# CIN tower on one core: one tiling mode, row sums on ScalarE, first tiles through a second queue, stores behind the tiles, a new GpSimd share in three steps

## Chip, cores and metric

The kernel runs on one core of one Trainium2 chip. The metric is the device time of one execution in microseconds (us). The kernel before takes 621.8 us, the median of three runs (620.63 to 622.19).

## What is computed

A recommender tower for 1024 examples, all in f32. Cut to what matters:

```python
e  = stack([tbl_f[ids[:, f]] for f in range(32)])      # 1024 x 32 fields x 16 numbers, gathered
x0 = xk = e
for W in (W0, W1, W2):                                 # 32x32x64, 32x64x64, 32x64x64
    xk = relu(einsum('bmd,bhd,mhk->bkd', x0, xk, W))   # all pairs of rows, contracted to 64 maps
    outs.append(sum(xk, axis=2))                       # sum over the 16 numbers
h = concat([*outs, dense_ctx], axis=1)                 # 1024 x 208
y = relu(relu(h @ W_top1 + b1) @ W_top2 + b2) @ W_top3 # 208 -> 512 -> 256 -> 1
```

## The kernel before

The 1024 examples are cut into 18 steps, of 16, 16, 32 and then fifteen times 64 examples (`ROWS_OF`). A step has three layers, 0 to 2. In a full step the moving data are 1024 columns, an example and one of its 16 numbers each, handled as two halves of 512.

Where the data come from: GpSimd gathers a step's rows of the tables with indirect DMAs into `emb` (`gather`, L302; 16 of them for a full step). SyncE's queue then writes them to a scratch in HBM (`store_rows`, L242, two DMAs) and reads them back in two forms: `x0g` (`load_x0g`, L249) and 16 tiles of `x0bc` (`load_tiles`, L267), in each of which 128 partitions hold shifted and repeated rows of x0. There are 24 slots for tiles, so a tile waits until the product that read its slot is done (`wait_free`).

What is done with them: in layers 1 and 2 each of the 16 tiles is multiplied by the layer's input (`x1` or `x2`), and TensorE contracts the products with the weights into one of two PSUM banks `y` (`contract`, L535: two matmuls of 64 columns of weights each, one for each half). VectorE makes 13 of the 16 products of a layer, two tiles at a time (`product`, L346), and GpSimd three (`layer`, L313); in the last two steps GpSimd takes 5 and 4 (`POOL_OF`). Layer 0 has a square and four products, two groups of two tiles, whose other operand is `x0g`, placed in PSUM by ScalarE.

ScalarE runs a fixed list in each step s: `place_x0g(s+1)` (L413, waits for the load of x0g), `square(s+1)`, `finish(s,1)`, `finish(s+1,0)`, pieces of the MLP, `finish(s,2)`. `finish` (L429) waits for TensorE, spreads the ReLU of the bank into PSUM for VectorE (four ACTIVATEs, L437), writes it to SBUF as `relu` (L449) and copies it to `x1_sb` or `x2_sb` for GpSimd (four, L454). For layer 2 it is instead 32 small ACTIVATEs of 16 columns, each with a sum (L444). The sums of layers 0 and 1 are made by VectorE (`sums`, L378, one reduction each, L383).

VectorE runs in step s: layer 1 of s, layer 0 of s+1, the sums of layer 0, layer 2 of s, the sums of layer 1. TensorE has the same order of layers. GpSimd runs layer 1 and layer 2 of s and issues between its products the gathers of step s+2 (`GATHERS_AFTER`: 1, 1, 8 behind the products of layer 1 and 1, 1, 4 behind those of layer 2). The gathers of steps 0 to 4 are issued at the start.

The examples go through the MLP in five chunks (steps 0-5, 6-9, 10-13, 14-16, 17). TensorE takes a piece of a chunk between the layers of a step (`mlp`, L582): two first pieces, two second ones, a third; ScalarE adds biases and stores `y` (`take`, L494). The last chunk is done at the end (`last_chunk`). `AHEAD` says, for the first four steps, ahead of which tile SyncE stores the next step's rows and loads its x0g; later steps do it behind the 16th.

Of the kernel before, what the change touches and what calls it, by code (L numbers as in the profile page):

```python
# [11 lines left out]
P = 128  # L12
# [35 lines left out]
POOL_OF = {0: (0, 0), 1: (0, 0), 2: (0, 0), STEPS - 2: (5, 4), STEPS - 1: (5, 4)}  # L48
POOL_COUNT = [POOL_OF.get(s, (3, 3)) for s in range(STEPS)]
POOL_BEFORE = {0: [], 3: [2, 3, 5], 4: [2, 3, 4, 5], 5: [2, 3, 4, 5, 5]}  # L50
GATHERS_AFTER = {1: [1, 1, 8], 2: [1, 1, 4]}
# [4 lines left out]
AHEAD = {0: (8, 12), 1: (6, 8), 2: (8, 12), 3: (8, 12)}  # L56
# [78 lines left out]
PIECES_OF_CHUNK = H1_TILES + H2_TILES + 1  # L135


def taken_before(s):

    return sum(2 if piece in (FIRST_A, FIRST_B) else 1 for i in range(s) for _, piece in PIECES.get(i, []))  # L140


def summed2_after(s):

    return FIRST_ROW[min(s + 1, LAST)] // 2 + (1 if s == LAST else 0)


def copies_after(s, l):

    return 4 * sum(1 for i in range(s + 1) if pool_tiles(i, l + 1))  # L150
# [6 lines left out]
def cin_tower_kernel(nc, table, ids, id_offset, dense_t, w0_a, w0_b, w0_sq, w1, w2,  # L157
                     wt1_a, wt1_b, bt1, wt2, bt2, wt3, x0_rows, out):
    with ExitStack() as ctx:
# [24 lines left out]
        relu = sb("relu", [P, 3, HALF])  # L184
        z = sb("z", [P, 3, BATCH // 2])
# [7 lines left out]
        y_sb = sb("y_sb", [1, CHUNK_B])  # L193
# [34 lines left out]
        summed = [sem(f"summed{l}") for l in range(3)]  # L228
# [3 lines left out]
        mlp_act = sem("mlp_act")  # L232
        stored = sem("stored")

        def y_bank(x):
            return y_ps[NUMBER[x] % 2]

# [3 lines left out]
        def _(sp):  # L241
# [25 lines left out]
            def load_tiles(s):  # L267
                store_at, load_at = AHEAD.get(s, (TILES, TILES))
                for j in range(TILES + 1):
# [10 lines left out]
                    rows = x0_rows[SHIFT[j]:SHIFT[j] + FIELDS, columns(s)].unsqueeze(1).to_broadcast(  # L280
                        [FIELDS, QUART, width(s)])
                    sp.dma_start(x0bc[:, slot(s, j), 0:width(s)], rows).then_inc(bc_in[s % 2][j // GROUP], 16)  # L282
# [15 lines left out]
            sp.wait_ge(stored, 16 * len(CHUNKS))  # L298

        @block.gpsimd  # L300
        def _(pool):
            def gather(s, a, b):  # L302
# [10 lines left out]
            def layer(s, l, x):  # L313
                if not pool_tiles(s, l):
                    return
                gathers = GATHERS_AFTER[l]
                done = 0 if l == 1 else sum(GATHERS_AFTER[1])
# [27 lines left out]
        def _(dve):  # L345
# [19 lines left out]
            def layer(s, l, x):  # L365
                for g, group in enumerate(groups_of(s, l)):
# [11 lines left out]
            def sums(s, l):  # L378
                if l == 2:
                    dve.wait_ge(relu_done[2], summed2_after(LAST))  # L380
                else:
                    dve.wait_ge(relu_done[l], s + 1)
                dve.tensor_reduce(z[:, l, FIRST_ROW[s] // 2:FIRST_ROW[s + 1] // 2],  # L383
                                  relu[:, l, 0:half(s)].rearrange("p (b d) -> p b d", d=DIM), AX_X,
                                  ALU.add).then_inc(summed[l], 1)

            def last_input():
                dve.wait_ge(summed[2], 1)
# [12 lines left out]
            for s in range(STEPS):  # L401
# [10 lines left out]
        def _(act):  # L412
            def place_x0g(s):  # L413
# [15 lines left out]
            def finish(s, l, x=None, x_sb=None):  # L429
# [54 lines left out]
            def output(c, signal, ps):  # L484
                n, first = CHUNK_ROWS[c], FIRST_ROW[CHUNKS[c][0]]
                act.wait_ge(mlp_mm, SIGNALS_OF_CHUNK * c + signal)
                if c > 0:

                    act.wait_ge(stored, 16 * c)
                act.activation(y_sb[:, 0:n], ps, ACT.Copy).then_inc(mlp_act, 1)  # L490
                act.wait_ge(mlp_act, PIECES_OF_CHUNK * (c + 1))
                act.dma_start(out[first:first + n, :].rearrange("b o -> o b"), y_sb[:, 0:n]).then_inc(stored, 16)

            def take(c, piece):  # L494
# [7 lines left out]
                else:  # L502
                    output(c, piece + 1, x0g_ps[0:1, 1, 0:n])
# [191 lines left out]
```

## Time and profile before

| | us |
|---|---|
| median of 3 runs | 621.8 |
| the profiled execution, its time | 623.85 |
| its span, first to last instruction | 622.1 |
| busy: PE 571.8, DVE 557.2, POOL 473.8, ACT 309.4 | |
| mean granted TensorE clock | 0.992 of full speed |

PE is TensorE, DVE VectorE, ACT ScalarE, POOL GpSimd, SP SyncE. The busy time of an engine leaves out its waits, and that of POOL also the 0.16 to 0.30 us that lie between a gather and the instruction ahead of it. A matmul's end is modelled, so that PE looks busy where short waits lie between matmuls. 622.1 us lie between the first and the last instruction, the other 1.75 us around them.

### The profile page before, as it was taken

To read this page: it belongs to the slowest core of one execution; us is meant where nothing else is said; L and a number is where in the kernel's file an instruction comes from. 1 tells how busy PE (TensorE), PEld (TensorE's weight loads), DVE (VectorE), ACT (ScalarE), POOL (GpSimd) and SP (SyncE) were. 2 spreads that over 40 slices of the span, in tenths; PEclk is the share of its full clock that TensorE was granted. 3 is DMA by queue.
4 is the path that set the end of the run, shared out by engine and by line. 5 is a ranking of instruction groups with operands and counts; after the bars stand their busy time and mean duration, and the time that the engine had idled before them with its cause. 6 is when DMAs were issued, how large, how long until landed. Compare 5 with 4: busy or idle time off the path is not lost.

```text
span 622.1 us, 8542 instructions
## 1 busy us (share of the span) xinstructions
PE 571.8 (92%) x2844; PEld 213.9 (34%) x2844; DVE 557.2 (90%) x367; ACT 309.4 (50%) x1373; POOL 473.8 (76%) x358
## 2 busy tenths in 40 slices
PE   0679779989999999999999999999999999999997
PEld 0545223323323333333333333333333333333344
DVE  0479899989999999999999998999999999979590
ACT  0233435454557737454555747354555747453442
POOL 6777148989888887879888888879888887948460
PEclk9998999999999999999999999999999999999997
DMA  4779998587785867687785858687886868587000
GB/s 110 195 209 279 331 346 290 213 308 274 270 311 195 301 208 282 235 309 274 284 303 207 300 203 286 222 307 273 299 293 207 285 217 300 201 303 271 1 1 0
DMA packets 58198, 150.93 MB, mean 243 GB/s; under 512 B 10822, under 2 KB 22730, under 8 KB 58154
## 3 DMA queue, kind: packets, MB, share of 16 engines
q1 hardware_dynamic: 49952, 148.27, 66.4%
q0 software_dynamic: 8192, 2.11, 2.9%
q8 instruction: 22, 0.36, 0.2%
q14 instruction: 22, 0.18, 0.1%
q10 hardware_dynamic: 10, 0.00, 0.0%
HBM read 147.20 MB, written 3.15 MB: 242 GB/s over the span
## 4 chain that ended last, share of the span: by engine, by line
PE 33%; DVE 33%; DMA 19%; issue 8%; SPq 3%; POOL 3%; ACT 1%; DVEq 0%; POOLq 0%
DVE prod L355 31%; PE y_ps L537 29%; DMA x0bc<-x_rows 18%; SPq L282 2%; DVE z L383 2%; PE x0g_ps L598 2%; POOL pool_prod L324 2%; POOL emb L309 1%; DMA emb<-table,row_sb 1%; DMA x_rows<-emb 1%; PE x0g_ps L621 1%; PE x0g_ps L603 1%; SPq L246 0%; ACT x_ps L437 0%; DMA off_sb<-id_offset 0%
## 5 line engine op out<-in xcount | busy, mean ns | idle before, releaser
L355 DVE TENSOR_TENSOR prod<-x0bc,x_ps 128x2048 f32<-128x2048 f32 (+3 forms) x290 | 466.4, 1681 | 15.9 <-ACT x_ps L437 10.6
L537 PE MATMUL y_ps<-prod,w_sb 128*64 128x512 f32 (+2 forms) x1920 | 393.0, 545 | 15.4 <-DVE prod L355 14.8
L309 POOL DMA_INDIRECT emb<-table,row_sb x256 | 244.7, 956 | 66.3 <-issue 63.5
L324 POOL TENSOR_TENSOR pool_prod<-x0bc,x_sb 128x1024 f32<-128x1024 f32 x96 | 228.2, 2383 | 62.0 <-ACT x_sb L454 34.8
L537 PEld LDWEIGHTS y_ps<-prod,w_sb 128*64 128x64 f32 x1920 | 133.2, 140 | 251.7 <-issue 204.1
L444 ACT ACTIVATE relu<-y_ps 128x16 f32<-128x16 f32 x480 | 79.6, 291 | 118.0 <-PE y_ps L537 118.0
L437 ACT ACTIVATE x_ps<-y_ps 64x512 f32<-64x512 f32 (+2 forms) x144 | 75.3, 523 | 94.4 <-PE y_ps L537 91.4
L537 PE MATMUL y_ps<-pool_prod,w_sb 128*64 128x512 f32 x384 | 98.8, 594 | 4.0 <-POOL pool_prod L324 4.0
L355 DVE TENSOR_TENSOR prod<-x0bc,x0g_ps 128x2048 f32<-128x2048 f32 (+2 forms) x36 | 73.5, 2050 | 24.9 <-DMA x0bc<-x_rows 18.9
L444 ACT ACTIVATION_READ_ACCUMULATOR relu<-y_ps 128x1 f32 x480 | 79.8, 317 | 0.0
L454 ACT ACTIVATE x_sb<-relu 64x512 f32<-64x512 f32 x120 | 75.4, 629 | 3.2
L537 PE MATMUL y_ps<-prod,w0s_sb 128*64 128x512 f32 (+2 forms) x288 | 61.5, 562 | 10.5 <-DVE prod L355 10.4
L537 PEld LDWEIGHTS y_ps<-pool_prod,w_sb 128*64 128x64 f32 x384 | 26.7, 137 | 60.0 <-issue 46.1
L421 ACT ACTIVATE x0g_ps<-x0g 128x1024 f32<-128x1024 f32 (+2 forms) x18 | 16.8, 933 | 58.9 <-DMA x0g<-x_rows 58.8
L537 PEld LDWEIGHTS y_ps<-prod,w0s_sb 128*64 128x64 f32 x288 | 19.7, 141 | 49.7 <-issue 25.0
L537 PE MATMUL y_ps<-squares,wsq_sb 128*64 128x512 f32 (+2 forms) x72 | 17.1, 554 | 17.0 <-ACT squares L427 17.0
L383 DVE TENSOR_REDUCE z<-relu 128x32 f32<-128x512 f32 (+2 forms) x37 | 23.1, 624 | 7.4 <-ACT relu L449 7.4
L449 ACT ACTIVATE relu<-y_ps 128x512 f32<-128x512 f32 (+2 forms) x37 | 20.4, 551 | 4.6 <-PE y_ps L537 3.7
L427 ACT ACTIVATE squares<-x0g 128x1024 f32<-128x1024 f32 (+2 forms) x18 | 17.0, 946 | 0.0
L598 PE MATMUL x0g_ps<-h,wt_sb 128*128 128x256 f32 (+1 forms) x64 | 14.6, 376 | 0.0
L537 PEld LDWEIGHTS y_ps<-squares,wsq_sb 128*64 128x64 f32 x72 | 5.1, 141 | 25.1 <-issue 25.0
L598 PEld LDWEIGHTS x0g_ps<-h,wt_sb 128*128 128x128 f32 x64 | 11.3, 190 | 5.8 <-issue 4.1
(34 smaller groups left out, 75.8 us busy)
## 6 DMA issues: line engine op xcount, KB each, us to landing
x0bc<-x_rows SPq DMA_DIRECT2D x240, 512.0 KB
x0g<-x_rows SPq DMA_DIRECT2D x15, 512.0 KB
emb<-table,row_sb POOLq DMA_INDIRECT x256
x0bc<-x_rows SPq DMA_DIRECT2D x32, 128.0 KB
x0bc<-x_rows SPq DMA_DIRECT2D x16, 256.0 KB
x_rows<-emb SPq DMA_DIRECT2D x15, 128.0 KB
w_sb<-w SPq DMA_DIRECT2D x2, 512.0 KB, 4.6
x_rows<-emb SPq DMA_DIRECT2D x16, 64.0 KB
```

The source lines that it names most:

```text
L309: pool.indirect_dma_start(emb[:, turn, DIM * n:DIM * (n + 1)], None, table, bass.IndirectOffsetOnAxis(row_sb[:, at:at + 1], 0)).then_inc(g ...
L324: pool.tensor_tensor(pool_prod[:, n % POOL_RING, 0:width(s)], x0bc[:, slot(s, j), 0:width(s)], x[:, 0:width(s)], ALU.mult).then_inc(pool_p ...
L355: made = dve.tensor_tensor(out, left, right, ALU.mult)
L383: dve.tensor_reduce(z[:, l, FIRST_ROW[s] // 2:FIRST_ROW[s + 1] // 2], relu[:, l, 0:half(s)].rearrange("p (b d) -> p b d", d=DIM), AX_X, AL ...
L421: act.activation(x0g_ps[:, :, 0:half(s)], x0g[:, 0:width(s)].rearrange("p (h c) -> p h c", h=2), ACT.Copy).then_inc(x0g_placed, 1)
L427: act.activation(squares[:, 0:width(s)], x0g[:, 0:width(s)], ACT.Square).then_inc(squared, 1)
L437: act.activation(x[MAPS * copy:MAPS * (copy + 1), h, 0:half(s)], ps[MAPS * h:MAPS * (h + 1), 0:half(s)], ACT.Relu).then_inc(spread_done[l], 1)
L444: act.activation(relu[:, l, cols], ps[:, cols], ACT.Relu, accum_out=z[:, l, at:at + 1]).then_inc(relu_done[l], 1)
L449: act.activation(relu[:, l, 0:half(s)], ps[:, 0:half(s)], ACT.Relu).then_inc(relu_done[l], 1)
L454: act.activation(x_sb[MAPS * copy:MAPS * (copy + 1), half(s) * h:half(s) * (h + 1)], relu[MAPS * h:MAPS * (h + 1), l, 0:half(s)], ACT.Copy ...
L537: made = pe.matmul(ps[MAPS * h:MAPS * (h + 1), 0:half(s)], w, moving[:, half(s) * h:half(s) * (h + 1)], start=first, stop=final)
L598: made = pe.matmul(x0g_ps[:, j, 0:n], wt2_sb[:, k, P * j:P * (j + 1)], h1[:, k, 0:n], start=k == 0, stop=k == H1_TILES - 1)
```

## The change

- **Tiling.** All matmuls of the MLP use 64 columns of weights, as the layers do: each of 128 becomes two (`by_halves`). The third piece has the roles swapped: h2 is the stationary operand, W_top3 the moving one, of one column, and y comes out as a column of 128 partitions, stored by one or two DMAs.
- **Sums.** Those of layers 0 and 1 go from one reduction on VectorE to 32 ACTIVATEs with an accumulator on ScalarE (`sums`, from `relu` to a buffer `spare` that nobody reads). VectorE keeps the two of the last step. Semaphores are raised by the last instruction of such a series alone.
- **First tiles.** Tiles 4, 5 and 10 to 13 of step 0 are loaded through ScalarE's queue.
- **Stores.** `AHEAD` has entries for steps 0 and 1 alone; in steps 2 and 3 the stores of the next rows and the load of its x0g come behind the 16 tiles.
- **GpSimd.** In steps 3 to 5 it makes two products of layer 1 instead of three (VectorE 14 instead of 13), and the gathers lie otherwise: 0, 5 and 1, 1, 9 in step 3; 0, 6 and 1, 1, 8 in steps 4 and 5.

```diff
-POOL_OF = {0: (0, 0), 1: (0, 0), 2: (0, 0), STEPS - 2: (5, 4), STEPS - 1: (5, 4)}
+POOL_OF = {0: (0, 0), 1: (0, 0), 2: (0, 0), 3: (2, 3), 4: (2, 3), 5: (2, 3), STEPS - 2: (5, 4), STEPS - 1: (5, 4)}
...
-GATHERS_AFTER = {1: [1, 1, 8], 2: [1, 1, 4]}
+GATHERS_AFTER = {1: [1, 1, 8], 2: [1, 1, 4], (3, 1): [0, 5], (3, 2): [1, 1, 9], (4, 1): [0, 6], (4, 2): [1, 1, 8],
+                 (5, 1): [0, 6], (5, 2): [1, 1, 8]}
...
-AHEAD = {0: (8, 12), 1: (6, 8), 2: (8, 12), 3: (8, 12)}
+AHEAD = {0: (4, 12), 1: (8, 10)}
+BY_SCALAR = [range(4, 6), range(10, 14)]
...
 # SyncE, load_tiles
+                    if s == 0 and any(j in tiles for tiles in BY_SCALAR):
+                        continue
...
 # VectorE
                 if s < LAST:
                     layer0(s + 1)
-                sums(s, 0)
                 layer(s, 2, x2_ps)
-                sums(s, 1)
-            sums(LAST, 2)
+            last_sums(1)
+            last_sums(2)
...
 # ScalarE
+            def sums(s, l):
+                act.wait_ge(relu_done[l], s + 1)
+                if l == 1 or s > 0:
+                    act.wait_ge(act_summed[1 - l], s + l)
+                for b in range(ROWS_OF[s] // 2):
+                    cols, at = slice(DIM * b, DIM * (b + 1)), FIRST_ROW[s] // 2 + b
+                    made = act.activation(spare[:, cols], relu[:, l, cols], ACT.Copy, accum_out=z[:, l, at:at + 1])
+                made.then_inc(act_summed[l], 1)
...
+            act.wait_ge(scratch_out[0], 32)
+            for j in BY_SCALAR[0]:
+                load_tile(act, 0, j)
             place_x0g(0)
             square(0)
+            for j in BY_SCALAR[1]:
+                load_tile(act, 0, j)
             finish(0, 0, x1_ps, x1_sb)
             for s in range(STEPS):
...
                     place_x0g(s + 1)
                     square(s + 1)
+                sums(s, 0)
                 finish(s, 1, x2_ps, x2_sb)
                 if s < LAST:
                     finish(s + 1, 0, x1_ps, x1_sb)
                 for c, piece in PIECES.get(s, []):
-                    take(c, piece)
+                    if piece != THIRD:
+                        take(c, piece)
+                if s < LAST:
+                    sums(s, 1)
+                for c, piece in PIECES.get(s, []):
+                    if piece == THIRD:
+                        take(c, piece)
...
 # TensorE
+            def by_halves(ps, w, moving, first, final):
+                for h in range(2):
+                    made = pe.matmul(ps[MAPS * h:MAPS * (h + 1)], w[:, MAPS * h:MAPS * (h + 1)], moving, start=first,
+                                     stop=final)
+                return made
+
+            def third(c, ps):
+                for b in range(0, CHUNK_ROWS[c], MAPS):
+                    half_of = slice(b % P, b % P + MAPS)
+                    for k in range(H2_TILES):
+                        made = pe.matmul(ps[half_of, b // P:b // P + 1], h2[:, k, b:b + MAPS], wt3_sb[:, k:k + 1],
+                                         start=k == 0, stop=k == H2_TILES - 1)
+                return made
```

ScalarE in a full step, before: from the placing of x0g of the next step (L421) to the sums of layer 2 (L444). y0_ps and y1_ps are the two banks.

```order
L421 ACTIVATE x0g_ps<-x0g 128x1024 [waits products,x0g_in]
L427 ACTIVATE squares<-x0g 128x1024 [waits squares_used]
L437 ACTIVATE x2_ps<-y0_ps 64x512 [waits products_used]
L437 ACTIVATE x2_ps<-y0_ps 64x512 x3
L449 ACTIVATE relu<-y0_ps 128x512 [waits summed1]
L454 ACTIVATE x2_sb<-relu 64x512 [waits relu1_done]
L454 ACTIVATE x2_sb<-relu 64x512 x3
L437 ACTIVATE x1_ps<-y1_ps 64x512 [waits products_used]
```

And in the changed kernel:

```order
L440 ACTIVATE x0g_ps<-x0g 128x1024 [waits products,x0g_in]
L446 ACTIVATE squares<-x0g 128x1024 [waits squares_used]
L484 ACTIVATE spare,z<-relu 128x16 [waits act_summed1,relu0_done]
L484 ACTIVATE spare,z<-relu 128x16 x31
L456 ACTIVATE x2_ps<-y0_ps 64x512 [waits products_used]
L456 ACTIVATE x2_ps<-y0_ps 64x512 x3
L468 ACTIVATE relu<-y0_ps 128x512 [waits act_summed1]
L473 ACTIVATE x2_sb<-relu 64x512 [waits relu1_done]
L473 ACTIVATE x2_sb<-relu 64x512 x3
```

The 32 sums of layer 0 stand between the square and the spreading of x2; the 32 of layer 1 stand further down, ahead of those of layer 2.

GpSimd in step 3, before, behind the 48 gathers of the first five steps:

```order
L324 TENSOR_TENSOR pool_prod<-x0bc,x1_sb 128x1024
L309 DMA emb<-table,row_sb 128x16 x8
L324 TENSOR_TENSOR pool_prod<-x0bc,x2_sb 128x1024
L309 DMA emb<-table,row_sb 128x16
L324 TENSOR_TENSOR pool_prod<-x0bc,x2_sb 128x1024
L309 DMA emb<-table,row_sb 128x16
L324 TENSOR_TENSOR pool_prod<-x0bc,x2_sb 128x1024
L309 DMA emb<-table,row_sb 128x16 x4
```

And in the changed kernel:

```order
L344 TENSOR_TENSOR pool_prod<-x0bc,x1_sb 128x1024 x2
L329 DMA emb<-table,row_sb 128x16 x5
L344 TENSOR_TENSOR pool_prod<-x0bc,x2_sb 128x1024
L329 DMA emb<-table,row_sb 128x16
L344 TENSOR_TENSOR pool_prod<-x0bc,x2_sb 128x1024
L329 DMA emb<-table,row_sb 128x16
L344 TENSOR_TENSOR pool_prod<-x0bc,x2_sb 128x1024
L329 DMA emb<-table,row_sb 128x16 x9
```

The last gather of the step comes behind nine in a row now, where there were four.

## Rows read from the trace of the kernel before

**Rows 1.** Page: the chain that ended last, shares by engine
```profile
PE 33%; DVE 33%; DMA 19%; issue 8%; SPq 3%; POOL 3%; ACT 1%; DVEq 0%; POOLq 0%
```

**Rows 2.** Timeline of DVE, one step: start us, us, instruction, idle before
```profile
220.64 0.68 DVE L383 TENSOR_REDUCE z<-relu 128x32 f32<-128x512 f32 x1
221.23 14.47 DVE L355 TENSOR_TENSOR prod<-x0bc,x_ps 128x1024 f32<-128x1024 f32 x8
235.61 2.28 DVE L355 TENSOR_TENSOR prod<-x0bc,x0g_ps 128x2048 f32<-128x2048 f32 x1
239.17 2.29 DVE L355 TENSOR_TENSOR prod<-x0bc,x0g_ps 128x2048 f32<-128x2048 f32 x1 [1.27 <-DMA x0bc<-x_rows]
```

**Rows 3.** Timeline of POOL, layer 2 of step 6 to that of step 7
```profile
209.11 2.38 POOL L324 TENSOR_TENSOR pool_prod<-x0bc,x_sb 128x1024 f32<-128x1024 f32 x1 [0.68 <-ACT x_sb L454]
...
218.71 0.98 POOL L309 DMA_INDIRECT emb<-table,row_sb  x1 [0.16 <-issue]
...
222.50 0.94 POOL L309 DMA_INDIRECT emb<-table,row_sb  x1 [0.30 <-issue]
...
243.78 2.37 POOL L324 TENSOR_TENSOR pool_prod<-x0bc,x_sb 128x1024 f32<-128x1024 f32 x1 [0.96 <-ACT x_sb L454]
```

**Rows 4.** Timeline of ACT, in step 7
```profile
232.50 1.03 ACT L421 ACTIVATE x0g_ps<-x0g 128x1024 f32<-128x1024 f32 x1 [3.51 <-DMA x0g<-x_rows]
233.47 1.04 ACT L427 ACTIVATE squares<-x0g 128x1024 f32<-128x1024 f32 x1
238.11 2.35 ACT L437 ACTIVATE x_ps<-y_ps 64x512 f32<-64x512 f32 x4 [3.61 <-PE y_ps L537]
```

**Rows 5.** Timeline of ACT: first sum of layer 2, then what follows its 32 sums
```profile
188.69 0.18 ACT L444 ACTIVATE relu<-y_ps 128x16 f32<-128x16 f32 x1 [8.40 <-PE y_ps L537]
...
193.86 3.26 ACT L473 ACTIVATE zt_a<-z 64x16 f32<-64x16 f32 x12
```

**Rows 6.** Timeline of POOL: last gathers of steps 3 and 15
```profile
118.83 0.94 POOL L309 DMA_INDIRECT emb<-table,row_sb  x1 [0.30 <-issue]
...
536.88 0.94 POOL L309 DMA_INDIRECT emb<-table,row_sb  x1 [0.30 <-issue]
```

**Rows 7.** Timeline of ACT: x0g of steps 5 and 17 placed
```profile
129.06 1.03 ACT L421 ACTIVATE x0g_ps<-x0g 128x1024 f32<-128x1024 f32 x1 [4.16 <-DMA x0g<-x_rows]
...
548.63 1.03 ACT L421 ACTIVATE x0g_ps<-x0g 128x1024 f32<-128x1024 f32 x1 [5.31 <-DMA x0g<-x_rows]
```

**Rows 8.** Timeline of POOL: layers 1 and 2 of step 3, layer 2 of step 16
```profile
85.82 2.36 POOL L324 TENSOR_TENSOR pool_prod<-x0bc,x_sb 128x1024 f32<-128x1024 f32 x1 [21.68 <-DMA x0bc<-x_rows]
...
105.42 2.37 POOL L324 TENSOR_TENSOR pool_prod<-x0bc,x_sb 128x1024 f32<-128x1024 f32 x1 [0.31 <-ACT x_sb L454]
...
557.82 9.39 POOL L324 TENSOR_TENSOR pool_prod<-x0bc,x_sb 128x1024 f32<-128x1024 f32 x4 [8.29 <-ACT x_sb L454]
```

**Rows 9.** Timeline of SP's queue, the first 60 us
```profile
14.07 5.14 SPq L282 DMA_DIRECT2D x0bc<-x_rows  x8
...
34.91 11.31 SPq L282 DMA_DIRECT2D x0bc<-x_rows  x16
...
52.09 0.51 SPq L257 DMA_DIRECT2D x0g<-x_rows  x1
```

**Rows 10.** Page: GB/s of DMA in 40 equal slices of the span
```profile
GB/s 110 195 209 279 331 346 290 213 308 274 270 311 195 301 208 282 235 309 274 284 303 207 300 203 286 222 307 273 299 293 207 285 217 300 201 303 271 1 1 0
```

**Rows 11.** Timeline of DVE: layer 2 of step 2
```profile
70.47 9.19 DVE L355 TENSOR_TENSOR prod<-x0bc,x_ps 128x512 f32<-128x512 f32 x9
```

**Rows 12.** Timeline of PE: a piece of the MLP between two layers; layer 2 of step 16
```profile
308.93 3.60 PE L537 MATMUL y_ps<-prod,w0s_sb 128*64 128x512 f32 x16
312.46 1.99 PE L598 MATMUL x0g_ps<-h,wt_sb 128*128 128x256 f32 x8
314.38 3.65 PE L537 MATMUL y_ps<-prod,w_sb 128*64 128x512 f32 x16
...
561.55 3.65 PE L537 MATMUL y_ps<-prod,w_sb 128*64 128x512 f32 x16
```

More of the change, by code:

```diff
@@ L134, with columns_out, outputs_before @@
 SIGNALS_OF_CHUNK = 5
-PIECES_OF_CHUNK = H1_TILES + H2_TILES + 1
+PIECES_OF_CHUNK = H1_TILES + H2_TILES
 def taken_before(s):
-    return sum(2 if piece in (FIRST_A, FIRST_B) else 1 for i in range(s) for _, piece in PIECES.get(i, []))
-def summed2_after(s):
-    return FIRST_ROW[min(s + 1, LAST)] // 2 + (1 if s == LAST else 0)
+    return sum(2 if piece in (FIRST_A, FIRST_B) else 1 for i in range(s) for _, piece in PIECES.get(i, [])
+               if piece != THIRD)
 def copies_after(s, l):
-    return 4 * sum(1 for i in range(s + 1) if pool_tiles(i, l + 1))
+    return sum(1 for i in range(s + 1) if pool_tiles(i, l + 1))
+def columns_out(c):
+    return -(-CHUNK_ROWS[c] // P)
+def outputs_before(s):
+    return sum(columns_out(c) for i in range(s) for c, piece in PIECES.get(i, []) if piece == THIRD)
 def slot(s, j):
@@ L227, in cin_tower_kernel @@
         relu_done = [sem(f"relu{l}_done") for l in range(3)]
-        summed = [sem(f"summed{l}") for l in range(3)]
+        act_summed = [sem(f"act_summed{l}") for l in range(2)]
+        last_summed = [sem(f"last_summed{l}") for l in (1, 2)]
         zt_ready = sem("zt_ready")
@@ L236, in y_bank, with load_tile @@
             return y_ps[NUMBER[x] % 2]
+        def load_tile(queue, s, j):
+            rows = x0_rows[SHIFT[j]:SHIFT[j] + FIELDS, columns(s)].unsqueeze(1).to_broadcast([FIELDS, QUART, width(s)])
+            queue.dma_start(x0bc[:, slot(s, j), 0:width(s)], rows).then_inc(bc_in[s % 2][j // GROUP], 16)
         block = ctx.enter_context(nc.Block())
@@ L296, in _, with gathers_after @@
                         sp.dma_start(dst, src).then_inc(mlp_in, 16)
-            sp.wait_ge(stored, 16 * len(CHUNKS))
+            sp.wait_ge(stored, 16 * sum(map(columns_out, range(len(CHUNKS)))))
         @block.gpsimd
         def _(pool):
+            def gathers_after(s, l):
+                return GATHERS_AFTER.get((s, l), GATHERS_AFTER[l])
             def gather(s, a, b):
@@ L315, in layer @@
                     return
[L316 to L317 removed]
+                gathers = gathers_after(s, l)
+                done = 0 if l == 1 else sum(gathers_after(s, 1))
                 pool.wait_ge(copied[l - 1], copies_after(s, l - 1))
@@ L376, in layer, with last_sums @@
                         product(s, n, group, x)
[L378 to L385, printed above, removed]
+            def last_sums(l):
+                dve.wait_ge(relu_done[l], STEPS)
+                dve.tensor_reduce(z[:, l, FIRST_ROW[LAST] // 2:],
+                                  relu[:, l, 0:half(LAST)].rearrange("p (b d) -> p b d", d=DIM), AX_X,
+                                  ALU.add).then_inc(last_summed[l - 1], 1)
             def last_input():
-                dve.wait_ge(summed[2], 1)
+                dve.wait_ge(last_summed[1], 1)
                 for h in range(2):
@@ L487, in output @@
                 if c > 0:
[L489 to L492, printed above, removed]
+                    act.wait_ge(stored, 16 * sum(map(columns_out, range(c))))
+                for col in range(columns_out(c)):
+                    rows = min(P, n - P * col)
+                    act.activation(y_sb[0:rows, col:col + 1], ps[0:rows, col:col + 1], ACT.Copy).then_inc(y_ready, 1)
+                act.wait_ge(y_ready, sum(map(columns_out, range(c + 1))))
+                for col in range(columns_out(c)):
+                    rows = min(P, n - P * col)
+                    act.dma_start(out[first + P * col:first + P * col + rows, :], y_sb[0:rows, col:col + 1]
+                                  ).then_inc(stored, 16)
             def take(c, piece):
```

79 lines of the change are left out of this document (39 added, 40 removed).

## The prediction

> **What bounds the kernel now.** I read the chain that ended last first: it is shared by PE and DVE, a third each, with 19% DMA [rows 1]. No engine bounds the kernel alone; the work goes round among them. So I followed one full step on each engine's timeline.
>
> DVE looks like the bound. The eight products of a layer take 14.38 us from their start to the next row's, a sum 0.59 to the next product [rows 2]. But ahead of the second group of layer 0 DVE waits 1.27 us for a tile: something hands over late. The reader is to see a ring behind this. Call H(s) the start of GpSimd's first product of layer 2 in step s, and G(s) the last gather of that step.
>
> 1. H to G: 209.11 to 222.50, 13.4 us [rows 3]. 9.6 of them lie ahead of the last four gathers, which come every 1.26 us (three in 3.79).
> 2. G to the placing of x0g: the gathered rows land, are stored, and x0g is loaded; ScalarE, which waits for that DMA, starts to place it at 232.50 [rows 4]: 10.0 us. Over steps 3 to 15, without step 5, where the MLP's input came ahead of it, the 12 values lie between 9.6 and 11.8 us, mean 10.35; the first and the last are 118.83 to 129.06 and 536.88 to 548.63 [rows 6, 7].
> 3. Placing and square: 0.97 us from one start to the next [rows 4], so 1.95 for both.
> 4. Then ScalarE waits 3.61 us for TensorE to end layer 1 [rows 4].
> 5. From the finish of layer 1 to H(7): 238.11 to 243.78, 5.67 us [rows 3, 4]. GpSimd waits 0.96 us for the copy that ends it.
>
> H to H is 34.67 us here, and 34.87 on average from H(6) = 209.11 to H(16) = 557.82 [rows 3, 8]. All links but 4 are rigid: the gathers of step s+2 lie in step s, x0g must land before it is placed, and ScalarE runs its list in order. Link 4 is the ring's slack, filled by DVE and TensorE.
>
> **The sums.** The change puts 32 sums into link 4, behind the square and ahead of the finish. The 32 of layer 2, with the same accumulator, start at 188.69, and the next ACTIVATE, which waits for nothing, at 193.86: 5.17 us [rows 5]. The new ones read SBUF instead of PSUM, which no row shows with an accumulator. Below, 4.8 us, since all but one semaphore go; above, the 12 copies from SBUF to SBUF in 3.26 us [rows 5], 0.275 each, would make 8.8 of 32. I take 5.2, from the row with the same form and all 128 partitions. Link 4 goes from 3.61 to 5.2 and no longer depends on TensorE: the ring becomes 13.4 + 10.35 + 1.95 + 5.2 + 5.67 = 36.55 us a step.
>
> The Trainium skill (ScalarE: Activation LUTs, What ACT_TABLE_LOAD costs) gives an ACTIVATE with immediate operands 186 ns and 0.833 ns a column, of which 93 ns overlap with the next; by that, an estimate, 32 of 16 columns take 3.4 us, and the time would be near 622. The trace disagrees: 162 ns each (5.17/32), a read of the accumulator going with it.
>
> The sums of layer 1 (another 5.2 us) and those of layer 2 end some 19 us behind H, ahead of the next placing at 13.4 + 10.35 = 23.7: no cost. DVE loses two sums, 1.19 us a step. Two layers of 14.38, two groups of some 2.25 and no sums make 33.3; in a ring of 36.55 that gain is idle time. GpSimd has 33.7 us of work (34.67 - 0.96) and waits 2.8.
>
> **GpSimd in steps 3 to 5.** The last run of gathers is nine long in step 3, eight in 4 and 5. H to G becomes 9.6 + 8 x 1.26 = 19.7 and 9.6 + 7 x 1.26 = 18.4: these steps pay 6.3 + 5.0 + 5.0 us. GpSimd has less to do in layer 1 there, but the ring passes through G, not through that. DVE's extra tile, 1.1 us a step, hides behind DVE's wait for the ring.
>
> From H(3) to H(16) there are 13 passes: 13 x (10.35 + 1.95 + 5.2 + 5.67) = 301.2, and 19.7 + 2 x 18.4 + 10 x 13.4 = 190.5: 491.7 us, where 557.82 - 105.42 = 452.4 were [rows 8]. **Cost: +39.3.**
>
> **The start.** The first tiles are bound by issue: eight in 5.14 us, 0.64 each [rows 9]. Six through the other queue save SyncE 3.8 us; ScalarE issues them while it would wait for x0g or TensorE, at nearly no cost (a placing 1 us late at worst). Counting issues and stores from 14.07 on, step 2's tiles start near 34.4 instead of 40.5 (the ninth issue of the run at 34.91), and x0g of step 3, bound by its gathers, near 50 instead of 52.09 [rows 9], with no tile of step 2 behind it any more. Layer 2 of step 2 waits for x0g and four tiles, 2.6 MB: at 346 GB/s [rows 10] 7.6 us, some 2 of latency and a product of 2.2, near 62 instead of 70.47 [rows 11]. The other tiles of step 3 land by 76, where GpSimd started at 85.82 [rows 8]. Layer 2 (9.2) and layer 1 with its full seventh group (15.5) end on DVE at 87, on TensorE near 89; H(3) = 89 + 5.7, some 94.5 instead of 105.42. **Gain: -11.** Bounds: -2 if DMA takes the head start back, -16 if more of it stays.
>
> **One tiling mode.** A visit to the MLP costs PE two changes of mode: 16 matmuls of 214 ns would end at 312.36, the piece starts at 312.46, its eight take 1.71, the next stream starts at 314.38, 0.21 late [rows 12]. 0.31 us a visit, some 17 visits, 5.3 us of PE. But 37 tiles a step at 4 x 214 ns are 31.7, with some 1.7 of MLP 33.4: TensorE waits 3 us of the ring anyway, and only the visits of step 17 and the end count, about 1 us. Halving doubles the matmuls at half the work, 0 to +0.4 us a piece, hidden alike; the third piece, 16 of one column for four of 256, lies between -0.5 and +1.5 us, hidden but for two. Two small stores for one add 0.2 us of ScalarE.
>
> **The end.** Behind H(16) lie 64.3 us (622.1 - 557.82). Layer 2 of step 16 starts on TensorE at 561.55 [rows 12], 3.7 behind H; with the ring late, DVE's products stand ready before H, and I put it 0.4 behind: -3.3, and -1.2 for the modes. **Gain: -4.5** (0 to -7).
>
> Sum: 39.3 - 11 - 4.5 = +23.8 on the profiled execution's 623.85 (span 622.1 and 1.75 around it): 647.7. That execution stands 2.05 above the median of 621.8; on the median's scale 645.6, taken as **645**.
>
> **Rivals.** *The ring is loose, and DVE's sums were the bound.* If link 2 shrinks by 3 us, the ring falls to GpSimd's 33.7: 13 x 33.7 = 438 for 452.4, with -11 and -4.5 a time of 592. For it: DVE is busy nearly throughout. Against: SyncE has waited for the gathers, so the load of x0g already has an idle queue. It decides when link 2 is below 7.5 us, which no step shows. 0.13.
>
> *The sums fit the idle time.* At 3.6 us or less for 32, link 4 stays: 13 x 1.6 = 20.8 less, 624. For it: fewer semaphores. Against: 5.17 in the row. 0.06. The figures of the Trainium skill (ScalarE: Activation LUTs) lead here.
>
> *Sums from SBUF are dear.* At 8.8 us the ring takes 13 x 3.6 = 47 more: 692. For it: the SBUF copies. Against: these have 64 partitions and move them to others. 0.04.
>
> **How the numbers follow.** The forecast has 0.77. Its own range is 630 to 662: sums of 4.8 to 5.9 us (-5 to +9), link 2 at 9.6 to 10.9 (-10 to +7), the start at -2 to -16 (+9 to -5), which won't all fall on one side. To hold 8 in 10 the range goes down to the second rival: 621 to 664. 0.3%, 1.9 us, is about what a measurement of this kernel can tell from no change. Faster: 0.13 and a sixth of the second rival, 0.14; same: half of that rival, 0.03; slower: the rest, 0.83.
>
> **What would show it.** Right: ScalarE goes from the square through the sums into the finish of layer 1 without waiting for TensorE; H to H is near 36.5; GpSimd waits 2.5 to 3 us a step for the copy and some 9 in steps 4 and 5; DVE waits 2 to 3 us a step in layer 0; H(3) is near 94.5, H(6) near 220. Wrong: a wait for TensorE ahead of that finish, H to H under 35, or 32 sums under 4 us.

## The result, and the profile after

| | before | changed |
|---|---|---|
| median, us (10 runs each, same chip) | 622.0 (620.63 to 625.19) | 680.2 (677.56 to 681.46) |
| ratio, 95% interval | | 1.0927 [1.0906, 1.0949] |
| span of the profiled execution, us | 622.1 | 678.3 |

645 was predicted, with a range of 621 to 664: the direction was right, the size was not. Where the chain that ended last was shared by PE and DVE, 33% each [rows 1], the page of the changed kernel now has every engine on it, with DMA first:

```profile
DMA 28%; DVE 16%; ACT 15%; POOL 12%; PE 10%; issue 7%; SPq 3%; DVEq 0%; POOLq 0%
```

The chain itself, in order of time (start us, us, what), writes the predicted ring out, here from the gathers of step 3 to the finish behind the sums:

```profile
122.62 0.94 POOL emb L329
124.13 0.98 issue
125.11 2.38 DMA emb<-table,row_sb
128.12 1.99 DMA x_rows<-emb
130.12 4.88 DMA x0g<-x_rows
135.05 0.94 issue
135.98 1.04 ACT squares L446
137.02 6.35 ACT spare L484 x64
```

Gathers land, are stored, x0g is loaded, placed and squared, and then come the 32 sums (64 records, each sum with a read of the accumulator): 6.35 us.

A plain step, from H(11) to H(12), on the timelines of POOL and ACT (the answer to [rows 3, 4]):

```profile
425.04 2.38 POOL L344 TENSOR_TENSOR pool_prod<-x0bc,x_sb 128x1024 f32<-128x1024 f32 x1 [3.80 <-ACT x_sb L473]
...
438.43 0.95 POOL L329 DMA_INDIRECT emb<-table,row_sb  x1 [0.30 <-issue]
...
461.99 2.37 POOL L344 TENSOR_TENSOR pool_prod<-x0bc,x_sb 128x1024 f32<-128x1024 f32 x1 [3.25 <-ACT x_sb L473]
```
```profile
448.12 1.03 ACT L440 ACTIVATE x0g_ps<-x0g 128x1024 f32<-128x1024 f32 x1 [3.76 <-DMA x0g<-x_rows]
449.08 1.04 ACT L446 ACTIVATE squares<-x0g 128x1024 f32<-128x1024 f32 x1
450.03 0.20 ACT L484 ACTIVATE spare<-relu 128x16 f32<-128x16 f32 x1
...
456.38 0.57 ACT L456 ACTIVATE x_ps<-y_ps 64x512 f32<-64x512 f32 x1
```

The last gather of the step starts at 438.43, 13.4 us behind H (later ones, left out here, belong to layer 1 of step 12). From there to the placing 9.7 us, placing and square 1.9, sums 6.35 without a wait for PE behind them, then 5.6 to the next H: 36.95 us, and GpSimd waits 3.25 for the copy.

But two steps are longer. Step 9, whose end holds the third piece of the MLP's first chunk, on the timelines of ACT, SP's queue and POOL:

```profile
356.57 0.87 ACTq L529 DMA_DIRECT2D out<-y_sb  x2
...
373.65 1.03 ACT L440 ACTIVATE x0g_ps<-x0g 128x1024 f32<-128x1024 f32 x1 [8.02 <-DMA x0g<-x_rows]
```
```profile
365.58 2.00 SPq L263 DMA_DIRECT2D x_rows<-emb  x2
368.99 0.55 SPq L274 DMA_DIRECT2D x0g<-x_rows  x1
```
```profile
344.11 2.37 POOL L344 TENSOR_TENSOR pool_prod<-x0bc,x_sb 128x1024 f32<-128x1024 f32 x1 [3.29 <-ACT x_sb L473]
...
357.50 0.95 POOL L329 DMA_INDIRECT emb<-table,row_sb  x1 [0.30 <-issue]
...
387.53 2.37 POOL L344 TENSOR_TENSOR pool_prod<-x0bc,x_sb 128x1024 f32<-128x1024 f32 x1 [9.72 <-ACT x_sb L473]
```

H to the last gather is 13.4 us as ever, but the store of the gathered rows goes out 8.1 us behind that gather (365.58 - 357.50), where step 11 has 2.4 (its store is at 440.80). Just ahead, at 356.57, ScalarE issued the two stores of y. The DMA queues in the 12 us from 355 on show what happened in between (queue, packets, MB, share of 16 engines' time):

```profile
q0 software_dynamic: 195, 0.05, 28.2%
...
q10 hardware_dynamic: 288, 0.00, 1.3%
```

q0 carries the gathers, q10 the 256 stores of 4 bytes each, with 32 packets more. By these shares a gather's packet took 278 ns (12 us x 16 x 28.2% / 195). The queues' figures alone do not say why; run u3_row below takes the stores away. Step 13 has the same picture.

The start, on SP's queue, then DVE's first product of layer 2 of step 2, and on ScalarE the placing of x0g of step 4 and the finish of layer 1 of step 3 (the answers to [rows 8, 9, 11]):

```profile
51.92 1.79 SPq L263 DMA_DIRECT2D x_rows<-emb  x2
58.07 0.55 SPq L274 DMA_DIRECT2D x0g<-x_rows  x1
...
77.74 1.24 SPq L263 DMA_DIRECT2D x_rows<-emb  x2
87.03 0.56 SPq L274 DMA_DIRECT2D x0g<-x_rows  x1
```
```profile
70.51 24.65 DVE L375 TENSOR_TENSOR prod<-x0bc,x_ps 128x512 f32<-128x512 f32 x17
```
```profile
91.62 1.03 ACT L440 ACTIVATE x0g_ps<-x0g 128x1024 f32<-128x1024 f32 x1 [6.95 <-DMA x0g<-x_rows]
...
99.87 2.33 ACT L456 ACTIVATE x_ps<-y_ps 64x512 f32<-64x512 f32 x4
```
```profile
105.49 2.37 POOL L344 TENSOR_TENSOR pool_prod<-x0bc,x_sb 128x1024 f32<-128x1024 f32 x1 [8.02 <-ACT x_sb L473]
```

x0g of step 3 goes out at 58.07, not near 50, and layer 2 of step 2 starts at 70.51, where it was 70.47. H(3), the last line, comes from POOL's timeline.

The prediction's sum against the trace, in us:

| stretch | predicted | measured | off by |
|---|---|---|---|
| start to H(3) | 94.5 | 105.49 | +11.0 |
| steps 3 to 5 | 126.0 | 127.27 | +1.3 |
| eight plain steps (6 to 8, 10 to 12, 14, 15) | 292.6 | 297.1 | +4.5 |
| steps 9 and 13 | 73.1 | 85.5 | +12.4 |
| behind H(16) | 59.8 | 62.9 | +3.1 |

These are +32.3 on a span put at 646.0, which is the 678.3. Two rows hold most of it: the gain at the start, none of which came, and two steps and a tail that the stores of y make long. The row of the tail hides errors of opposite sign, told apart further down.

### The profile page after: what moved, and what is told of

The parts are those of the page before. It is cut to its first block, busy times and chain, and to the rows that moved or that the text cites. A ratio compares the mean times of both kernels' runs of the same rounds, so it can differ in the third digit from the quotient of the medians.

```text
span 678.3 us, 10944 instructions
## 1 busy us (share of the span) xinstructions
PE 583.8 (86%) x3048; PEld 212.0 (31%) x3048; DVE 544.3 (80%) x332; ACT 503.3 (74%) x3361; POOL 466.1 (69%) x355
## 4 chain that ended last, share of the span: by engine, by line
DMA 28%; DVE 16%; ACT 15%; POOL 12%; PE 10%; issue 7%; SPq 3%; DVEq 0%; POOLq 0%
DVE prod L375 16%; ACT spare L484 11%; DMA x0bc<-x_rows 9%; DMA x0g<-x_rows 8%; PE y_ps L588 8%; POOL emb L329 7%; DMA emb<-table,row_sb 6%; DMA x_rows<-emb 5%; POOL pool_prod L344 5%; ACT x_ps L456 2%; ACT squares L446 2%; SPq L253 1%; PE x0g_ps L636 1%; SPq L263 1%; SPq L313 0%
## 5 line engine op out<-in xcount | busy, mean ns | idle before, releaser
L344 POOL TENSOR_TENSOR pool_prod<-x0bc,x_sb 128x1024 f32<-128x1024 f32 x93 | 220.7, 2380 | 120.1 <-ACT x_sb L473 96.2
L588 PEld LDWEIGHTS y_ps<-prod,w_sb 128*64 128x64 f32 x1932 | 137.2, 139 | 248.6 <-issue 197.4
L484 ACT ACTIVATE spare<-relu 128x16 f32<-128x16 f32 x992 | 196.9, 202 | 0.1
L484 ACT ACTIVATION_READ_ACCUMULATOR spare<-relu 128x1 f32 x992 | 187.1, 189 | 0.0
L375 DVE TENSOR_TENSOR prod<-x0bc,x0g_ps 128x2048 f32<-128x2048 f32 (+2 forms) x36 | 73.7, 2050 | 73.1 <-issue 52.0
L588 PE MATMUL y_ps<-prod,w0s_sb 128*64 128x512 f32 (+2 forms) x288 | 72.3, 639 | 21.3 <-DVE prod L375 21.2
L588 PEld LDWEIGHTS y_ps<-pool_prod,w_sb 128*64 128x64 f32 x372 | 24.9, 138 | 80.7 <-POOL pool_prod L344 53.1
L588 PE MATMUL y_ps<-squares,wsq_sb 128*64 128x512 f32 (+2 forms) x72 | 19.2, 611 | 28.0 <-ACT squares L446 28.0
L636 PE MATMUL x0g_ps<-h,wt_sb 128*64 128x256 f32 (+2 forms) x160 | 15.5, 346 | 0.7 <-ACT h L510 0.7
```

The source lines that it names most:

```text
L344: pool.tensor_tensor(pool_prod[:, n % POOL_RING, 0:width(s)], x0bc[:, slot(s, j), 0:width(s)], x[:, 0:width(s)], ALU.mult).then_inc(pool_p ...
L375: made = dve.tensor_tensor(out, left, right, ALU.mult)
L484: made = act.activation(spare[:, cols], relu[:, l, cols], ACT.Copy, accum_out=z[:, l, at:at + 1])
L588: made = pe.matmul(ps[MAPS * h:MAPS * (h + 1), 0:half(s)], w, moving[:, half(s) * h:half(s) * (h + 1)], start=first, stop=final)
L636: made = pe.matmul(ps[MAPS * h:MAPS * (h + 1)], w[:, MAPS * h:MAPS * (h + 1)], moving, start=first, stop=final)
```

## The experiments

Times below are medians, each against runs of the kernel before on the same chip (medians 621.6 to 622.7). Four runs undo one step of the change each, from the changed kernel's 680.2.

**u1_sums: the sums of layer 0 back on VectorE.**

```diff
 # VectorE
                     layer0(s + 1)
+                sums0(s)                  # one tensor_reduce, as before
                 layer(s, 2, x2_ps)
 # ScalarE
-                sums(s, 0)
                 finish(s, 1, x2_ps, x2_sb)
```

> The changed kernel, with the sums of layer 0 given back to VectorE, at the place they had before; the sums of layer 1 stay on ScalarE. Theory (ring): between the square and the finish of layer 1 ScalarE waits for TensorE again, a full step goes from 37.0 us back to some 34.9, H(3) to H(16) loses 13 x 2.1 = 27 us: near 653. Rival (it is ScalarE's load as such, 992 sums and their reads, that sets the pitch, wherever they stand): half of the 384 us of records is gone, but the steps stay near 37, within 5 us of 680.

641.1 us (ratio 1.030 [1.026, 1.034]): 39 less, more than either said. The timeline of ACT has the wait for PE again:

```profile
315.93 2.33 ACT L463 ACTIVATE x_ps<-y_ps 64x512 f32<-64x512 f32 x4 [3.28 <-PE y_ps L594]
```

From the square's start (311.61) to this finish are 4.3 us, against 7.3 in the changed kernel (449.08 to 456.38): 3.0 us in a plain step. Not every step gains that: steps 3 to 5 gain 12.5 together, since the new slack also swallows part of their late gathers, and steps 9, 10, 13 and 14 gain 11.1. H(3) to H(16) falls by 41.0 us in all, to 468.9; H(3) comes 2.0 earlier, and the end behind H(16) is 3.4 longer. I had taken the ring of before, 34.9, as the floor; here a plain step goes down to GpSimd's own 34.0 (H(7) 252.47, H(6) 218.27: 34.2). The sums of layer 1, which VectorE no longer makes, are the likely reason; b4_dve below bears on it.

**u2_gathers: steps 3 to 5 as before** (`POOL_OF` and `GATHERS_AFTER` without their entries for 3, 4 and 5).

> The changed kernel, with GpSimd's share and the places of the gathers in steps 3 to 5 as before (three products of layer 1, gathers 1, 1, 8 and 1, 1, 4). Theory (ring through the last gather): steps 3, 4 and 5 fall from 43.4, 41.9 and 42.0 us to some 37 each, 16 us less: near 664. Rival (layer 1 of those steps waits for GpSimd's third product, which the change took away): no gain or a loss, 678 to 690.

662.0 us (1.064 [1.060, 1.068]), 18.2 less; the three steps take 112.7 us together instead of 127.3, 14.5 less. Step 3 on POOL's timeline:

```profile
104.64 2.37 POOL L343 TENSOR_TENSOR pool_prod<-x0bc,x_sb 128x1024 f32<-128x1024 f32 x1 [2.10 <-ACT x_sb L472]
...
142.03 2.38 POOL L343 TENSOR_TENSOR pool_prod<-x0bc,x_sb 128x1024 f32<-128x1024 f32 x1 [3.66 <-ACT x_sb L472]
```

H(3) to H(4) is 37.4 where it was 43.4. The ring passes through the last gather, as the theory has it. The other 3.7 us lie outside these steps, and this edit does not explain them; f1_relu, whose edit left the sums at 6.35 us, differs from the changed kernel by 3.2 (below).

**u3_row: y as a row again.**

```diff
-                for b in range(0, CHUNK_ROWS[c], MAPS):
-                    half_of = slice(b % P, b % P + MAPS)
-                    for k in range(H2_TILES):
-                        made = pe.matmul(ps[half_of, b // P:b // P + 1], h2[:, k, b:b + MAPS], wt3_sb[:, k:k + 1], ...)
+                for k in range(H2_TILES):
+                    made = pe.matmul(ps[0:1, 0:n], wt3_sb[:, k:k + 1], h2[:, k, 0:n], ...)
...
-                    act.dma_start(out[first + P * col:first + P * col + rows, :], y_sb[0:rows, col:col + 1])
+                act.dma_start(out[first:first + n, :].rearrange("b o -> o b"), y_sb[:, 0:n])
```

> The changed kernel, with the MLP's output as one row again: the third piece has one weight column against the rows of h2, y is one partition, and each of the five chunks is stored by one transfer of a row instead of by transfers of 4 bytes a partition. Theory (the 4-byte stores hold up the gathers that are under way): steps 9 and 13 fall from 43.4 and 42.1 us to some 37, 11.5 us less: near 668.5; the share of the gathers' queue in the 12 us behind the store falls from 28% to some 5%. Rival (the stall is the third piece's place in ScalarE's list, ahead of the sums of layer 2): both steps stay over 41, 678 to 682.

662.8 us (1.064 [1.060, 1.068]), 17.4 less. Step 9 is short again, and the queue of the gathers in the 12 us from 355 on, with the store at 357.27, is as elsewhere (POOL's timeline, then the queues):

```profile
344.67 2.38 POOL L344 TENSOR_TENSOR pool_prod<-x0bc,x_sb 128x1024 f32<-128x1024 f32 x1 [3.23 <-ACT x_sb L473]
...
381.54 2.38 POOL L344 TENSOR_TENSOR pool_prod<-x0bc,x_sb 128x1024 f32<-128x1024 f32 x1 [3.14 <-ACT x_sb L473]
```
```profile
q0 software_dynamic: 191, 0.05, 3.7%
```

36.9 us for the step, 37 ns for a gather's packet. Steps 9 and 13 give the expected 11.5 us against the changed kernel's profile; against those of u2_gathers, u4_ahead and f1_relu, which have the same stores and take 83.0, 83.2 and 82.9 us for the two steps, it is 9. The rest is the end, which I had not expected. The last store of y, changed kernel, then this one:

```profile
670.77 0.51 ACTq L529 DMA_DIRECT2D out<-y_sb  x1
```
```profile
658.74 0.21 ACTq L525 DMA_DIRECT2D out<-y_sb  x1
```

It starts 7.5 us ahead of the end of the span with 64 stores of 4 bytes (670.77, 678.3), and 1.5 us ahead with one row (658.74, 660.2). Behind H(16) lie 56.7 us now, not 62.9.

**u4_ahead: stores of steps 3 and 4 ahead of the last tiles** (`AHEAD` with `2: (8, 12), 3: (8, 12)` added).

> The changed kernel, with the stores and the load of x0g of steps 3 and 4 put ahead of the last tiles again in steps 2 and 3 (behind tile 8 and tile 12), as before; steps 0 and 1 stay as changed. Theory (the start is lost because these two stores stand behind all 16 tiles and SyncE then waits for them to land, 6.2 and 9.3 us): the load of x0g of step 3 goes out near 52 instead of 58, H(3) near 97 to 100 instead of 105.5, 5 to 8 us less: 672 to 675. Rival (ScalarE's sums between the square and the finish hold the start): H(3) over 103, 678 or more.

672.8 us (1.081 [1.077, 1.084]), in the expected range and for another reason: x0g of step 3 goes out at 52.59 as the theory said, but H(3) is 104.21, a gain of 1.3. Another 4.4 us lie between H(3) and H(16) and 1.2 behind; I can't put them down to the edit: f1_relu, with the start of the changed kernel, has 4.7 less between H(3) and H(16) too, and its H(3) is 107.50. The theory of the start fell with this run. The finish ahead of H(3) no longer waits for x0g or the sums but for TensorE:

```profile
98.60 2.33 ACT L456 ACTIVATE x_ps<-y_ps 64x512 f32<-64x512 f32 x4 [5.52 <-PE y_ps L588]
```

TensorE is late because layer 2 of step 2 starts on VectorE at 71.16 here, as late as in the changed kernel. Both b1_four and b2_head, below, bear on that.

**p1_place: the same sums on ScalarE, elsewhere.**

```diff
-                sums(s, 0)
                 finish(s, 1, x2_ps, x2_sb)
...
                 if s < LAST:
-                    sums(s, 1)
+                    sums(s + 1, 0)
+                    sums(s, 1, 0)         # first half
...
                 finish(s, 2)
+                if s < LAST:
+                    sums(s, 1, 1)         # second half
```

> The changed kernel with all 992 sums still on ScalarE, but none between the square and the finish of layer 1: those of layer 0 stand right behind the finish that makes their input, and those of layer 1 half ahead of and half behind the sums of layer 2. Theory (it is their place in the ring): a full step falls from 37.0 to between 34.0 and 35.2 us, 650 or less. Rival (ScalarE's load, wherever the sums stand): the steps stay at 37, over 672.

649.6 us (1.044 [1.040, 1.047]), with all 992 sums still on ScalarE. Plain steps fall to 34.0 to 34.8 (H(6) 219.34, H(7) 253.31, H(8) 288.13, H(9) 322.31). So it is the place of the sums, not ScalarE's load. The steps with late gathers and with stores of y stay long here: 37.5 to 38.9 us for steps 3 to 5, 40.0 and 40.1 for 9 and 13.

**p2_late: the 4-byte stores a step later**, behind the placing and the square (`store_out(c)` moved there).

> The changed kernel; the MLP's output is computed as there, but the 4-byte stores of the first three chunks are issued a step later, behind the placing of x0g and the square, when the gathers of the step have landed. Theory (stores and gathers collide): steps 9 and 13 fall to some 37 us, 11.5 us less: near 668.5, with the tail unchanged at 63. Rival (4-byte stores cost the same wherever they stand, or the gathers were late for another reason): 678 to 682, with two steps over 41 us.

674.9 us (1.082 [1.078, 1.086]), 5 less, between theory and rival. The steps are 39.0 and 38.7 (H(9) 346.34, H(10) 385.37, H(11) 424.07), then 37.2 and 39.5. The stores now lie among the tiles' loads; the queues in the 12 us from 371 on:

```profile
q1 hardware_dynamic: 829, 3.02, 97.3%
q10 hardware_dynamic: 271, 0.00, 15.5%
```

Away from the gathers they share the engines with the tiles, and the step behind each is 1.2 and 2.7 us longer than in u3_row (37.5 and 36.9). Of the 39.0, 2 us are a store of the gathered rows of step 11 that took 4.6 us to land, not 2.6, ahead of any store of y; that stays open.

**b1_four: all four single steps undone.** What is left of the change: 64 columns of weights in the MLP's two hidden layers, the sums of layer 1 on ScalarE, six tiles through its queue, the stores of steps 1 and 2.

> The four single steps together: sums of layer 0 on VectorE, GpSimd's share and gathers of steps 3 to 5 as before, the output as one row, stores of steps 3 and 4 ahead of the last tiles. One tiling mode, the sums of layer 1 on ScalarE and the six first tiles through its queue stay. Theory (four separate prices): alone they took 39.1, 18.2, 17.4 and 7.4 us off 680.2; if they add, 598; by the pieces, H(3) near 103, 13 steps at GpSimd's own 34.0 and a tail of 57 give 602 and, with 1.75 around it, 604. Range 597 to 608. Rival (they share their gain, the ring stays at the 34.9 of before): 614 to 622.

615.6 us: ratio 0.9892 [0.9858, 0.9925], about 1% faster than the kernel before, and 64.6 below the changed one where the single gains add to 82.1. H(3) to H(16) is 447.9 us, 34.45 a step (before 452.4 [rows 8]), and 59.2 lie behind (before 64.3):

```profile
105.16 2.38 POOL L343 TENSOR_TENSOR pool_prod<-x0bc,x_sb 128x1024 f32<-128x1024 f32 x1 [0.27 <-ACT x_sb L479]
...
553.01 2.38 POOL L343 TENSOR_TENSOR pool_prod<-x0bc,x_sb 128x1024 f32<-128x1024 f32 x1 [8.18 <-ACT x_sb L479]
```

The single gains do not add: from u1_sums on, the other three give 26.6 us of span (638.8 to 612.2) where alone they gave 43.0. In a ring without slack every delay counts in full; once link 4 has slack again, part of it is swallowed there. That part is small: steps 3 to 5 lose 12.6 us here where u2_gathers alone took 14.5, and steps 9, 10, 13 and 14 lose 9.7 where u3_row alone took 11.9. Most of the missing 16.4 is what could not be put down to an edit in the first place, the 7.4 of u4_ahead and 3.7 of u2_gathers.

**b2_head: b1_four with the start of before.**

> As the four together, but with the start of the kernel before: all tiles through SyncE's queue, stores and loads of x0g behind tiles 8 and 12, 6 and 8, 8 and 12, 8 and 12. Theory (the start is set by what DMA moves until step 3, not by how fast its transfers are issued): H(3) within 2 us of the four together, and the time too. Rival (issue was the limit, as the prediction had it): H(3) later by 5 us or more, and the time as much.

615.2 us, H(3) 105.48 against 105.16: the six tiles through the other queue and the shifted stores of steps 0 and 1 are worth nothing. In b1_four the store of step 3's rows and the load of its x0g stand here on SP's queue:

```profile
48.44 1.21 SPq L262 DMA_DIRECT2D x_rows<-emb  x2
49.69 2.55 SPq L252 DMA_DIRECT2D x0bc<-x_rows  x4
52.36 0.54 SPq L273 DMA_DIRECT2D x0g<-x_rows  x1
```

In b2_head they are at 48.42 and 52.38, in u4_ahead at 48.66 and 52.59. The three share the gathers of the first four steps, 32 at 1.25 us from 4.4 on, the last at 43.3. SyncE waits for it to land before it stores the rows, 4.4 us in b1_four, and x0g goes out 4 us behind that store. In the kernel before it was 52.09 as well; none of the orders tried brings it near 50. From 55 to 60 the DMA engines are full here, and not in the changed kernel, where SyncE waits between store and load with nothing behind them (`from:to`, five engines' busy time, clock, DMA share, GB/s):

```profile
55.00:60.00 5.00, 4.81 (x38) 2.25 (x38) 4.56 (x5) 0.93 (x2) 3.78 (x5) 1.00 1.01 331
```
```profile
55.00:60.00 5.00, 4.77 (x38) 2.00 (x36) 4.88 (x5) 0.00 (x0) 3.78 (x5) 1.00 0.41 100
```

Both ways VectorE gets the first tiles of step 3 at 65 (64.91 and 65.53): once with the loads of step 2 ahead of them, once with an idle gap. That the engines' load until 65 sets the start is argued from these rows, not shown by a run; fewer gathers or fewer bytes at the start were not tried.

**b3_whole and b4_dve: what makes b1_four faster than before.** In b3_whole the two hidden layers use all 128 columns of a weight tile again (`by_halves` returns one matmul); in b4_dve VectorE makes the sums of layer 1 too.

> As the four together, but the two hidden layers of the MLP use all 128 columns of a weight tile again, so that TensorE changes its mode about 17 times. Theory (0.31 us a visit, 5.3 us in all, hidden while TensorE waits for VectorE): 0 to 2 us above the four together, 615 to 618. Rival (TensorE stands in the chain with 27% of the span, so that the visits count in full): 619 to 621.

> As the four together, but the sums of layer 1 go back to VectorE too, behind the products of layer 2. Theory (VectorE sets the pitch there: two layers of 14.38, two groups of 2.25 and the sums): 0.59 us a step, 13 steps, 7.7 us more: near 623, as the kernel before. Rival (GpSimd's own 34.0 us a step set it): no change, 614 to 617.

b3_whole: 618.4 us (0.9955 [0.9927, 0.9984]), 2.8 above b1_four. The ring hides the modes, H(16) being 553.59 against 553.01; the end does not, 62.3 us behind H(16) against 59.2. But the change of form is not the whole of these 3.1 us. The last chunk's second layer, in b3_whole, b1_four and u1_sums:

```profile
609.90 3.28 PE L635 MATMUL x0g_ps<-h,wt_sb 128*128 128x64 f32 x16 [0.40 <-ACT h L516]
```
```profile
608.48 1.15 PE L636 MATMUL x0g_ps<-h,wt_sb 128*64 128x64 f32 x32 [0.68 <-ACT h L516]
```
```profile
628.50 1.98 PE L642 MATMUL x0g_ps<-h,wt_sb 128*64 128x64 f32 x32 [0.68 <-ACT h L517]
```

Over these matmuls the granted clock is 0.57 in b3_whole, 1.00 in b1_four and 0.50, the lower of TensorE's two levels (1.2 GHz), in u1_sums. So the halves take 1.15 us at the upper level and 1.98 at the lower, where whole tiles took 3.68 (the profile of the kernel before, 615.6 to 619.4, at 0.50). In the 2 us before, TensorE was busy for 1.10 us in b3_whole, 0.70 in b1_four and 0.69 in u1_sums; what decided the level is not shown. At the lower level the halves would have gained 1.7 us in this layer (3.68 less 1.98); so some of the 3.1 is likely the clock, which differs between the two profiles. b4_dve: 619.1 us (0.9959 [0.9936, 0.9982]); H(3) to H(16) is 452.2 us (104.47 to 556.67), 4.3 more than in b1_four. That is half of the 7.7, between theory and rival; that there is no room for all of it between VectorE's pitch and GpSimd's is my reading. Both intervals lie below 1, so either part alone keeps the kernel a little faster than before, by 0.4%.

**b5_place: all sums on ScalarE at p1_place's places, the rest as b1_four.**

> The changed kernel with all sums on ScalarE, but outside the stretch from the square to the finish of layer 1, with the output as a row, GpSimd's share and gathers of steps 3 to 5 as before, and the stores of steps 3 and 4 ahead. VectorE loses 0.59 us a step against the four together. Theory (VectorE was the bound there, GpSimd comes next at 34.0 us): H(3) to H(16) falls from 447.9 to some 442, 609 to 612. Rival (ScalarE, with 31 us of work in a step of 34, now hands over late): 615 to 622.

615.3 us (0.990 [0.986, 0.994]), no better than b1_four; H(3) to H(16) 449.0 us, not 442. In six of these 13 steps GpSimd waits under 0.6 us for the copy, in the others 0.6 to 2.1. The 0.59 us taken off VectorE bought nothing; who hands over late in the other steps I did not settle.

**f1_relu: the function of the sums.** The changed kernel with Relu in place of Copy in `sums`.

> The changed kernel, with the function of its sums changed from Copy to Relu, as in the sums of layer 2 (their input is not negative, so nothing else changes). Theory (it is the source in SBUF that makes a sum 0.199 us instead of 0.157 to 0.162): the pitch stays, 678 to 682. Rival (it is the function): 32 sums in 5.0 us, 1.3 us a step less, near 663.

677.0 us (1.088 [1.083, 1.094]), and 32 sums from 351.31 to 357.66 on ACT's timeline, 6.35 us as with Copy. The rival falls: with the same function as layer 2's sums and a destination in SBUF like theirs, a source in SBUF takes 0.199 us a sum. In this same run the 32 of layer 2, from PSUM, start from 438.10 to 442.98, 0.157 apart (0.162 with the semaphores of before [rows 5]). The run also shows how far apart the profiles of two such kernels can lie: H(3) is 107.50 where it was 105.49, and H(3) to H(16) 505.1 us where it was 509.9.

## Why the prediction was wrong, step by step

- **The ring, links 1 to 5: right.** ScalarE goes from the square through the sums into the finish without a wait for TensorE, H to H is 37.1 us on average over the eight plain steps (36.55 predicted; the links add to 36.57, with which the sum goes on), GpSimd waits 3.2 to 3.8 us. p1_place shows the place in the ring as the cause.
- **The sums, mis-sized.** "I take 5.2, from the row with the same form": measured 6.35, since the source is SBUF (f1_relu). Link 2, put at 10.35, gave some of it back: 9.7 in step 11. Together +4.5 us over eight steps. The 3.4 us that I worked out from the Trainium skill (ScalarE: Activation LUTs, What ACT_TABLE_LOAD costs) are further off: the figures there name no read of the accumulator, which the trace has as 32 of the 64 records. The time beside them, near 622, was not worked out rightly: with such sums link 4 would have gone back to TensorE's 3.61, which makes the 624 of the second rival.
- **GpSimd in steps 3 to 5: right.** +16.3 predicted against the ring's pitch; u2_gathers gave 14.5 back in these steps.
- **The start: the first step that failed.** "Gain: -11" came as 0 (105.49 for 105.42 [rows 8]). The step in it is x0g of step 3, "near 50 instead of 52.09". In the changed kernel its row store stands behind all 16 tiles of step 2, at 51.92, and SyncE waits 6.2 us for it to land: x0g goes out at 58.07. The 12 us from there to layer 2 of step 2 were right (70.51, 12.4). With early stores x0g is at 52.4, but tiles of step 2 lie behind it again and the same way takes 17.8 us (70.17 in b1_four). Either way layer 2 starts where it did before, at 70.47 [rows 11], and not near 62: 8.5 of the 11 us. I had taken the earlier x0g from the one order and the empty queue behind it from the other. A second store, of step 4, then lands 9.3 us behind its issue (77.74 to 87.03), and the finish ahead of H(3) waits for x0g and the sums, at 99.87; without that wait it started at 98.60 (u4_ahead).
- **The stores of y: the second step that failed, and the larger.** "Two small stores for one add 0.2 us of ScalarE" counted the issue and not the transfer. They cost 9 to 11.5 us in steps 9 and 13 and 6 at the end (u3_row). Without them the kernel takes 662.8, inside the range, but with the start still wrong: that would have been luck.
- **One tiling mode: right in the ring, too small at the end.** Hidden in the steps, as forecast; behind H(16) the halves are worth up to 3.1 us (b3_whole), where I had 1.2 for the modes. The Trainium skill (TensorEngine Tiling (Array Packing), Key Properties) says that a change of mode drains TensorE. The 0.31 us of a visit [rows 12] fit that; the 3.1 do not show it, since they hold whole tiles against halves and a different granted clock as well.
- **The end: -4.5 came as -1.4** (62.9 for 64.3), by errors that half cancel. The start of layer 2 of step 16 on TensorE was right, 0.15 us behind H(16) = 615.36 where 0.4 was forecast:

```profile
615.51 3.60 PE L588 MATMUL y_ps<-prod,w_sb 128*64 128x512 f32 x16
```

  The halves gave more than forecast (up to 3.1 for 1.2), and the last 4-byte store took 6 us that stood nowhere in the sum. Without the 4-byte stores the end is 56.7, 7.6 less than before.

## What to carry to other kernels

When stages pass work round in a ring, price a new piece by where it stands in the ring, not by how busy its engine is: the same 992 sums cost 31 us less at another place of ScalarE's list. A store is a transfer as well as an issue; look at the size of its pieces and at what is under way when it goes out. And before counting on faster issue, ask what the first late transfer waits for.

## What was not expected of the hardware

With stores of y as 4-byte pieces under way, gathers on another queue took 278 ns a packet instead of 37 (u3_row), and with 64 pieces the span ended 7.5 us behind the start of the last store's issue, with a row of as many bytes 1.5. An ACTIVATE of 128x16 with a sum, back to back, takes 0.199 us from SBUF and 0.157 from PSUM, and the function, Copy or Relu, makes no difference to the former (f1_relu). In the last 10 us the granted clock falls to 0.50 in some profiles of the same matmuls and not in others: 32 of them took 1.15 us at 1.00 (b1_four) and 1.98 at 0.50 (u1_sums).
